# Tokens split three to one over two expert passes, with the experts' second layer in fp32

### Which function is being tuned?

```python
h = tok(x)                  # embedding, linear memory scan, 4 layers of LN -> GELU MLP (128 -> 512 -> 128), head to 64
h = h + attn0(ln(h))        # softmax(z z^T / 8) z within each sequence of 128
h = h + moe(ln(h))          # 8 experts 64 -> 256 -> 64, top 1, capacity ceil(1.25 T / 8), dropped tokens to zero
h = h + attn1(ln(h))        # 8 heads, windows of 64, relative bias
h = h + ffn(ln(h))          # router, 6 experts with three layers, top 2

def moe(x):                 # the part that the change touches most
    idx = argmax(softmax(x @ gate_w + gate_b)); pos = rank of the token within its expert
    buf[idx, pos] = x       # kept while pos < C
    hmid = relu(einsum('ecd,edf->ecf', buf, w1) + b1)
    ybuf = einsum('ecf,efd->ecd', hmid, w2) + b2
    return ybuf[idx, pos] * prob
```

### What does the change do?

1. The parts of the tokens are groups 0 to 2 and group 3, instead of two groups each. `STEPS` brings groups 0 to 2 ahead of group 3. Both passes still work on all slots.
2. The experts' second layer takes the fp32 hidden values and fp32 weights in one matmul, where before it took three fp16 matmuls of high and low halves. The fp16 copies of the hidden values (ScalarE, GpSimd) and of the weights (VectorE) go.
3. The heads' outputs are transposed and projected in fp32, without the split into halves on VectorE.
4. Of the last group's four weighted sums, two go to GpSimd.
5. The choice of the two best experts uses one multiplication less behind the softmax.
6. All four engines' orders and the list of filler matmuls are new: 127 of them, where 213 stood.

```diff
-STEPS = """0.0 0.1 1.0 1.1 2.0 2.1 3.0 3.1 0.2 0.3 1.2 1.3 2.2 2.3 3.2 3.3"""
+STEPS = """0.0 0.1 0.2 1.0 1.1 1.2 2.0 2.1 0.3 2.2 3.0 1.3 3.1 3.2 2.3 3.3"""
 WARM = """
-embed:2=21 up:0.1=2 turn:2=8 turn:3=12 prep:4=4 turn:4=3 up:4.0=7 down:5.0=1 turn:6=3 up:6.0=5
-down:9.0=3 context:0=4 fturn:0=5 gate:0=7 down:10.0=7 up:11.1=2 mid:0.3=1 out:0.2=1 down:14.0=1 out:0.5=1
-xturn:2=1 head:2=2 down:15.0=2 head:3=3 zturn:2=13 score:3=1 context:3=3 scores:0=1 fturn:3=1 keys:1=4
-gate:3=5 place:3=3 turned:2=2 slots:1.1=2 out:1.0=9 out:1.5=1 router:0=2 first:0.0=1 out:1.6=3 applied:7=1
-project:1=1 second:0.1=3 third:0.0=24 turn_a1:2=8 keys:2=3 third:0.2=1 scores:8=1 third:0.3=1 project:3=1 router:3=1
-first:3.2=2 logits:3=1 second:3.0=1 third:2.2=1 third:3.2=4 third:3.3=2
+turn:1=11 score:0=1 context:0=4 down:14.0=5 fturn:0=2 gate:0=5 fturn:1=11 place:0=1 gate:1=4 turn:15=5
+place:1=5 xturn:3=2 head:3=3 zturn:3=15 score:3=3 slots:1.0=24 mid:1.0=9 out:1.1=4 slots:1.4=2 mid:1.4=1
+third:0.2=1 second:3.0=1 logits:3=1 second:3.1=2 third:3.1=2 third:3.3=3
 """
 ORDER_PE = """
...
+gate:2 place:1 up:15.0 up:15.1 place:2 down:15.0 down:15.1 down:15.2 down:15.3 xturn:3 head:3 zturn:3 score:3 slots:0.0 slots:0.1 context:3 mid:0.0
+mid:0.1 slots:0.2 slots:0.3 out:0.0 mid:0.2 out:0.1 mid:0.3 fturn:3 out:0.2 mid:0.4 gate:3 out:0.3 mid:0.5 place:3 slots:0.4 out:0.4 mid:0.6 out:0.5
+mid:0.7 out:0.6 out:0.7 slots:1.0 mid:1.0 slots:1.1 out:1.0 slots:1.2 mid:1.1 mid:1.2 out:1.1 out:1.2 mid:1.3 slots:1.3 slots:1.4 mid:1.4 out:1.3
+mid:1.5 out:1.4 mid:1.6 turn_a1:0 out:1.5 mid:1.7 keys:0 queries:0 out:1.6 out:1.7 turn_a1:1 scores:0 scores:1 queries:1 scores:2 turned:0 keys:1
...
-    PART = [0, 0, 1, 1]
+    PART = [0, 0, 0, 1]
...
-                    signal(nc.gpsimd.tensor_tensor(hmp[:, m % 2, 1, :, :], hm[:, m % 2, :, :], hmp[:, m % 2, 0, :, :], ALU.subtract), hmp_ready, m + 1)
...
-                if what == "third" and n[1] % 2 == 1 and n[0] < NG - 1:
+                if what == "third" and n[1] % 2 == 1 and n != (NG - 1, GT - 1):
...
-                        for hidden in (hm[:, m % 2, c, :], hmp[:, m % 2, 0, c, :]):
-                            last = nc.scalar.activation(hidden, wide.bank(("em", b, e, c))[:, 0:CAP], ACT.Relu, scale=1.0 / WS16,
-                                                        bias=cols[:, R_E1 + e * EC + c:R_E1 + e * EC + c + 1])
-                        last.then_inc(wide.freed["act"], 1)
+                        nc.scalar.activation(hm[:, m % 2, c, :], wide.bank(("em", b, e, c))[:, 0:CAP], ACT.Relu, scale=1.0 / WS16,
+                                             bias=cols[:, R_E1 + e * EC + c:R_E1 + e * EC + c + 1]).then_inc(wide.freed["act"], 1)
...
-                    if g == NG - 1:
+                    if g == NG - 1 and j >= GT // 2:
...
-                            mm(bank, hmp[:, k, 0, c, s0:s1], e_w2p[:, 0, q, c, :], start=(c == 0), stop=False)
-                            mm(bank, hmp[:, k, 0, c, s0:s1], e_w2p[:, 1, q, c, :], start=False, stop=False)
-                            last = mm(bank, hmp[:, k, 1, c, s0:s1], e_w2p[:, 0, q, c, :], start=False, stop=(c == EC - 1))
+                            last = mm(bank, hm[:, k, c, s0:s1], e_w2[:, q, c, :], start=(c == 0), stop=(c == EC - 1))
...
-                    turn_rows(("oT", n))
+                    pe.wait_ge(o_ready, n + 1)
+                    turns(("oT", n), [o[:, n % 2, j, :] for j in range(GT)], W)
...
-                        mm(b, zt[:, j * P:(j + 1) * P], hi, start=False, stop=False)
-                        last = mm(b, zt[:, j * P:(j + 1) * P], lo, start=False, stop=(j == GT - 1))
+                        last = mm(b, oT[:, g % 2, j * P:(j + 1) * P], wst[0:W, C_P:C_P + W], start=False, stop=(j == GT - 1))
```

More of the change, by code:

```diff
@@ L34 @@
[L34 to L49, removed]
@@ L50 @@
-turned:14 second:1.2 applied:13 turned:15 applied:14 applied:15 third:1.0 third:1.1 turn_o:3 rows:2 third:1.2 project:3 first:2.0 router:2 first:2.1
-first:2.2 second:2.0 third:1.3 second:2.1 logits:2 rows:3 second:2.2 router:3 first:3.0 first:3.1 second:3.0 first:3.2 logits:3 third:2.0 second:3.1
-third:2.1 third:2.2 second:3.2 third:2.3 third:3.0 third:3.1 third:3.2 third:3.3
+tokens:0 tokens:1 memory:0 memory:1 embed:0 tokens:2 tokens:3 memory:2 cols:0 embed:1 turn:0 prep:4 up:0.0 embed:2 up:0.1 memory:3 turn:1 down:0.0
@@ new lines @@
+down:0.1 down:0.2 down:0.3 up:1.0 turn:2 embed:3 up:1.1 up:2.0 up:2.1 down:1.0 down:1.1 down:1.2 down:1.3 turn:3 down:2.0 down:2.1 down:2.2 up:3.0
+up:3.1 down:2.3 turn:4 down:3.0 down:3.1 down:3.2 up:4.0 up:4.1 down:3.3 down:4.0 turn:5 down:4.1 down:4.2 down:4.3 turn:6 up:5.0 up:5.1 up:6.0 up:6.1
+down:5.0 down:5.1 down:5.2 turn:7 down:5.3 turn:8 down:6.0 down:6.1 down:6.2 down:6.3 up:7.0 up:7.1 up:8.0 down:7.0 turn:9 up:8.1 turn:10 down:7.1
+down:7.2 down:7.3 up:9.0 up:9.1 down:8.0 down:8.1 down:8.2 down:8.3 up:10.0 up:10.1 down:9.0 down:9.1 down:9.2 down:9.3 turn:11 turn:12 down:10.0
@@ new lines @@
+down:10.1 down:10.2 down:10.3 up:11.0 up:11.1 up:12.0 xturn:0 up:12.1 head:0 turn:13 down:11.0 down:11.1 down:11.2 down:11.3 up:13.0 up:13.1 down:12.0
+down:12.1 down:12.2 down:12.3 down:13.0 down:13.1 down:13.2 xturn:1 down:13.3 head:1 xturn:2 turn:14 zturn:0 head:2 score:0 zturn:1 score:1 context:0
+zturn:2 context:1 score:2 up:14.0 context:2 up:14.1 down:14.0 down:14.1 fturn:0 down:14.2 down:14.3 gate:0 fturn:1 place:0 fturn:2 gate:1 turn:15
+gate:2 place:1 up:15.0 up:15.1 place:2 down:15.0 down:15.1 down:15.2 down:15.3 xturn:3 head:3 zturn:3 score:3 slots:0.0 slots:0.1 context:3 mid:0.0
@@ new lines @@
+mid:0.1 slots:0.2 slots:0.3 out:0.0 mid:0.2 out:0.1 mid:0.3 fturn:3 out:0.2 mid:0.4 gate:3 out:0.3 mid:0.5 place:3 slots:0.4 out:0.4 mid:0.6 out:0.5
+mid:0.7 out:0.6 out:0.7 slots:1.0 mid:1.0 slots:1.1 out:1.0 slots:1.2 mid:1.1 mid:1.2 out:1.1 out:1.2 mid:1.3 slots:1.3 slots:1.4 mid:1.4 out:1.3
+mid:1.5 out:1.4 mid:1.6 turn_a1:0 out:1.5 mid:1.7 keys:0 queries:0 out:1.6 out:1.7 turn_a1:1 scores:0 scores:1 queries:1 scores:2 turned:0 keys:1
+turned:1 values:0 values:1 scores:3 scores:4 turn_a1:2 scores:5 applied:0 turned:2 applied:1 keys:2 queries:2 turned:3 scores:6 scores:7 applied:2
@@ new lines @@
+applied:3 turned:4 scores:8 turned:5 applied:4 turned:6 applied:5 turned:7 turn_o:0 applied:6 applied:7 turned:8 scores:9 scores:10 turn_o:1 project:0
+turn_a1:3 scores:11 keys:3 project:1 queries:3 values:2 turned:9 values:3 scores:12 rows:0 scores:13 applied:8 router:0 applied:9 turned:10 turned:11
+scores:14 scores:15 first:0.0 applied:10 applied:11 turned:12 turned:13 logits:0 turn_o:2 applied:12 second:0.0 rows:1 project:2 router:1 applied:13
+first:1.0 first:1.1 turned:14 turned:15 logits:1 first:0.1 first:0.2 first:1.2 applied:14 second:1.0 applied:15 second:0.1 second:0.2 turn_o:3
@@ L53 @@
+second:1.1 project:3 third:0.0 third:0.1 third:0.2 rows:2 second:1.2 first:2.0 router:2 third:0.3 third:1.0 third:1.1 rows:3 third:1.2 third:1.3
+first:3.0 logits:2 first:2.1 router:3 first:3.1 first:2.2 second:3.0 second:2.0 second:2.1 second:2.2 first:3.2 logits:3 second:3.1 second:3.2
+third:2.0 third:2.1 third:2.2 third:2.3 third:3.0 third:3.1 third:3.2 third:3.3
 """
 ORDER_ACT = """
-tokens:0 tokens:1 tokens:2 tokens:3 cols:0 turn:0 prep:4 turn:1 up:0.0 up:0.1 up:1.0 up:1.1 turn:2 turn:3 up:2.0 up:2.1 up:3.0 up:3.1 turn:4 up:4.0
@@ L56 @@
[L56 to L63, removed]
@@ L64 @@
-weights:14 logits:1 first:1.0 first:1.1 second:1.0 turn_o:2 first:1.2 choice:1 turned:13 weights:15 turned:14 second:1.1 turned:15 turn_o:3 rows:2
-first:2.0 router:2 first:2.1 first:2.2 second:2.0 rows:3 logits:2 second:2.1 first:3.0 router:3 choice:2 second:3.0 first:3.1 first:3.2 logits:3
+tokens:0 tokens:1 tokens:2 tokens:3 cols:0 turn:0 prep:4 up:0.0 up:0.1 turn:1 turn:2 up:1.0 up:1.1 up:2.0 up:2.1 turn:3 up:3.0 up:3.1 turn:4 up:4.0
+up:4.1 turn:5 turn:6 up:5.0 up:5.1 up:6.0 up:6.1 turn:7 turn:8 up:7.0 up:7.1 up:8.0 turn:9 up:8.1 turn:10 up:9.0 up:9.1 up:10.0 up:10.1 turn:11
@@ new lines @@
+turn:12 up:11.0 up:11.1 xturn:0 up:12.0 up:12.1 turn:13 up:13.0 up:13.1 xturn:1 xturn:2 turn:14 zturn:0 zturn:1 score:0 score:1 zturn:2 score:2
+up:14.0 up:14.1 fturn:0 fturn:1 fturn:2 turn:15 up:15.0 up:15.1 gates:0 gates:1 gates:2 xturn:3 zturn:3 score:3 slots:0.0 slots:0.1 mid:0.0 mid:0.1
+slots:0.2 mid:0.2 slots:0.3 fturn:3 mid:0.3 mid:0.4 gates:3 slots:0.4 mid:0.5 mid:0.6 mid:0.7 slots:1.0 mid:1.0 slots:1.1 mid:1.1 slots:1.2 mid:1.2
+mid:1.3 slots:1.3 slots:1.4 mid:1.4 mid:1.5 turn_a1:0 mid:1.6 mid:1.7 keys:0 queries:0 turn_a1:1 weights:0 weights:1 queries:1 keys:1 turned:0
@@ new lines @@
+turned:1 values:0 values:1 weights:2 turn_a1:2 weights:3 turned:2 weights:4 keys:2 queries:2 turned:3 weights:5 turned:4 weights:6 turned:5 weights:7
+turned:6 turned:7 weights:8 turn_o:0 turned:8 turn_o:1 weights:9 turn_a1:3 keys:3 queries:3 turned:9 weights:10 values:2 values:3 weights:11 rows:0
```

(73 more changed lines are left out.)

28 lines of the change are left out of this document (7 added, 21 removed).

### What did one profiled run look like?

How to read it: one execution, slowest core, us unless ns; L and a number is a source line. 1 busy time by engine, 2 the same in 40 slices (tenths; PEclk the granted TensorE clock), 3 DMA queues, 4 the chain that set the end, 5 groups by cost and what they waited for, 6 DMA issues and landing times.

```text
span 343.6 us, 7251 instructions
## 1 busy us (share of the span) xinstructions
PE 302.6 (88%) x2498; PEld 202.9 (59%) x2498; DVE 236.8 (69%) x906; ACT 187.9 (55%) x354; POOL 129.0 (38%) x179
## 2 busy tenths in 40 slices
...
GB/s 46 260 155 265 1 3 2 0 2 0 2 0 3 0 2 19 91 0 14 29 38 25 9 2 2 14 50 48 42 41 16 15 2 15 2 3 1 17 0 31
DMA packets 24206, 10.87 MB, mean 32 GB/s; under 512 B 18935, under 2 KB 22759, under 8 KB 24169
## 3 DMA queue, kind: packets, MB, share of 16 engines
q1 hardware_dynamic: 22682, 8.05, 10.0%
...
## 4 chain that ended last, share of the span: by engine, by line
DVE 33%; PE 33%; POOL 11%; issue 9%; ACT 7%; DMA 6%; DVEq 0%; POOLq 0%; ACTq 0%
PE bank L1395 29%; DVE st L1006 5%; POOL expert_rows L737 4%; POOL rstd L705 4%; DVE hn L1018 3%; PE bank L1401 3%; DVE zf L1018 2%; DMA yg<-expert_outputs,idx_g 2%; DVE mv L1009 2%; POOL yg L711 2%; DVE stream L1153 2%; DMA expert_outputs<-scan_io 2%; ACT gT L835 1%; DVE shares L1381 1%; DVE zs L1030 1%
## 5 line engine op out<-in xcount | busy, mean ns | idle before, releaser
L1395 PEld LDWEIGHTS bank<-w,gT 128*128 128x128 f32 x512 | 60.5, 192 | 4.3 <-ACT gT L898 2.5
L1395 PE MATMUL bank<-w,gT 128*128 128x128 f32 x512 | 62.0, 276 | 1.0 <-ACT gT L898 0.9
L704 POOL TENSOR_SCALAR ve<-mv 128x4 f32<-128x4 f32 x36 | 9.8, 271 | 141.2 <-DVE mv L1009 140.6
L1395 PE MATMUL bank<-ones 128*128 128x512 f16 x213 | 57.6, 393 | 2.0 <-DVEq L1180 1.0
L1395 PE MATMUL bank<-work,w1p 128*128 128x512 f16 x192 | 46.3, 379 | 1.6 <-DVE work L1116 0.9
L898 ACT ACTIVATE gT<-bank,cols 128x512 f32<-128x512 f32 x64 | 39.8, 695 | 12.1 <-PE bank L1395 12.0
L705 POOL TENSOR_TENSOR rstd<-ve,neg_half 128x4 f32<-128x4 f32 x36 | 39.7, 1102 | 3.0
L889 ACT ACTIVATE work<-bank,cols 128x512 f16<-128x512 f32 x16 | 12.6, 790 | 47.6 <-PE bank L1401 47.6
L1395 PEld LDWEIGHTS bank<-ones 128*128 128x128 f16 x213 | 20.6, 101 | 22.3 <-issue 7.0
L1395 PEld LDWEIGHTS bank<-work,w1p 128*128 128x128 f16 x192 | 17.9, 98 | 22.1 <-DVE work L1116 3.3
L745 POOL TENSOR_TENSOR wst<-hm,wst 128x640 f16<-128x640 f32 x16 | 22.7, 1418 | 18.2 <-ACT wst L942 15.4
...
## 6 DMA issues: line engine op xcount, KB each, us to landing
...
```

The source lines that it names most:

```text
L1395: return nc.tensor.matmul(o_, l_, r_, start=start, stop=stop)
```

### How fast was the old version?

| | |
|---|---|
| Median of three runs | 344.9 us (344.28 to 348.42) |
| Profiled execution | 345.64 us, span 343.6 us |
| Mean granted TensorE clock | 0.981 of full speed |
| TensorE busy | 302.6 us (88%) |
| VectorE busy | 236.8 us (69%) |
| ScalarE busy | 187.9 us (55%) |
| GpSimd busy | 129.0 us (38%) |

### Did it help?

Change in run time: -4.2%.

The change makes the kernel faster: 333.98 us as the median of four runs (330.33 to 337.58) against 344.59 us before, with a ratio of 0.958 (95% interval 0.948 to 0.967). The profiled execution took 330.33 us, its span is 328.0 us. The forecast was 332 us.

What follows compares the result with a forecast made beforehand. The prediction took TensorE to bound the kernel: 344.9 - 19 (filler) - 4 (idle time) + 10 (fp32 second layer) - 1 (last sums) = 331 us, stated as 332 us because a new hole can open at the last group; range 322 to 343 us.

Steps and rivals of the forecast that it cites:

- 4 us of idle time: On TensorE, the 3.97 us of idle time behind 24 fillers, before attention on the second part's outputs, should go too.
- the last sums: At the kernel's end, the changed last sums were to give about 1 us on VectorE.
- TensorE bounds the kernel: TensorE is busy for nearly all of the span; middle and late waits chain through it, broken by token round trips to experts.
- 86 fewer fillers: On TensorE, filler falls from 213 to 127 matmuls at 0.22 us each, about 19 us less, if waits shrink with it.
- The hole at 260 to 275 us closes: Attention starts after both expert passes, with twelve tiles whose inputs are back, so TensorE's wait for the second part's outputs closes.
- The fp32 second layer costs TensorE 10 us: In the experts' second layer, 288 fp16 records (14.1 us) become 192 fp32 records of about 24 us: 10 us more.
- GpSimd's subtractions and ScalarE's second copy lie off the path: Both go with the fp16 halves, but were held to be off the path, as these engines are busy 38% and 55%.
- The feared way to a slower time: The last group's 41 us chain to its expert rows landing, only some 20 covered: 15 us exposed, clock drop, about 353 us.

### Why was the prediction right, and where its reasons were not?

**The total.** 332 us were forecast, and the kernel took 333.98 us, with 344.59 us before (ratio 0.958). The main cause of the gain is the new split and order of steps, on the condition of the fp32 second layer. With the change's code but the old split and orders, the kernel took 350.5 us (ratio 1.012). With the new split and orders but the second layer in fp16 halves, it took 348.6 us (ratio 1.006) in the better of two forms tried; no order was made for it. Neither half alone gains; both together gain 4.2%. That the sum came so close is in part luck, as misses cancel. It took off 4 us of idle time where 9.4 us went, 5.4 us too little. Against that, it took off 1 us for the last sums, which gave none, and put the heads' outputs in fp32 at nothing: their transposes and products take TensorE 2.4 + 4.4 us, where the fp16 halves took 1.6 + 1.6 us, 3.6 us more.

**"TensorE bounds the kernel" was right.** Of the 15.6 us that the span lost, 6.2 us are TensorE's busy time (302.6 to 296.4 us) and 9.4 us its idle time (41.0 to 31.6 us).

**"86 fewer fillers (matmuls of ones that nobody reads) are 19 us, if the waits shrink with them" was right, but only with its condition.** Taking 86 fillers out of the old kernel and nothing else made it slower, 354.1 us (ratio 1.021). The largest loss came where a burst had kept the clock up: behind transposes that had 13 fillers ahead of them, the granted clock was 0.56 from 200 to 212 us, where it had been 1.00, and the lag grew from 4.1 to 7.8 us. The wait for the second part's return stood as 8.25 us of idle time and cost nothing more, as its end came 8.7 us late and the lag ahead of it was 9.3 us. The granted clock behind it was 0.50, the 1.2 GHz level, until TensorE had worked on. The Trainium skill, "TensorE: Matmul & The Clock Gate", Part 1, describes the slow level as the default, which activity lifts; this trace agrees, with 0.50 at 280 to 284 us, 0.57 at 284 to 290 us and 1.00 from there. The old kernel had the same 0.50 from 274 to 278 us, behind its 3.97 us of idle time. Fillers are a mark of where waits are, and a cheap guard of the clock, not a cost to be saved.

**"The hole at 260 to 275 us closes" was right, but it was named as the only place.** Group 2's attention, which had waited behind 32 fillers and 3.97 us of idle time, now starts at 239.36 us with no wait. With the tokens split two and two under the new orders, a 6.21 us hole is back and the kernel takes 339.4 us (ratio 0.981): the split is worth about 2.3% of the old time (0.981 - 0.958), some 8 us. In the traces it is 8.7 us, of which the hole is some 5.6 us and the half clock behind it some 3.1 us. The larger part came with the rest of the new steps, orders and fillers: under the two-and-two split they bring the ratio from 1.012 to 0.981, about 3.1% or 11 us. The forecast named no place for it. The layers at the start are a likely one: with three groups in flight instead of two, matmuls on the tile of ones take 9.9 us of the first 130 us, where they took 29.1 us. How much of the 11 us is the layers alone was not measured.

**"The fp32 second layer costs TensorE 10 us" was right.** 14.1 us of busy time became 24.1 us. The price in time was less: the change's whole code under the old orders, this layer and the heads' outputs in fp32 with it, was slower by 1.2%, some 4 us.

**The step that failed: "GpSimd's subtractions and ScalarE's second copy lie off the path".** The busy shares of 38% and 55% belong to the old order, where a pass shared TensorE with layers or attention. There the change's code gained nothing in sum (350.5 us); what the lighter engines gave back against the dearer products was not separated. In the new order, little such work stands between the experts of a pass. With the fp16 layer, four ScalarE copies of 0.54 us and a subtraction stand between an expert's first layer and its second, and TensorE waits for them (for the first expert, the second layer starts 0.09 us after the subtraction's end, behind 1.78 us of idle time): with the subtractions on VectorE the two passes take 53.1 us instead of 40.2 us, with a clock of 0.73 in the first instead of 1.00. So the fp32 layer, booked as a cost of 10 us, is what the reordering stands on. The subtraction of a 128 x 640 tile took 1.40 us on GpSimd and 0.83 us on VectorE, a factor of 1.7; the Trainium skill, "GPSIMD Engine Reference", section 4.1, puts GpSimd at about twice VectorE's time for elementwise operations with two inputs, and the runs come near to that.

**"The last sums give about 1 us" failed in size.** From the first product of the last group's last layer to the last sum, it took 7.7 us before (333.56 to 341.25 us) and 8.2 us after (316.42 to 324.57 us). The timelines of the kernel after show why, VectorE first and then GpSimd:

```profile
318.77 0.56 DVE L1364 TENSOR_TENSOR shares<-bank,route 128x384 f32<-128x384 f32 x1 [0.20 <-PE bank L1378]
320.16 0.56 DVE L1364 TENSOR_TENSOR shares<-bank,route 128x384 f32<-128x384 f32 x1 [0.83 <-POOL share L743]
```

```profile
319.03 1.00 POOL L743 TENSOR_TENSOR share<-shares 128x384 f32<-128x384 f32 x1
...
321.98 0.99 POOL L743 TENSOR_TENSOR share<-shares 128x384 f32<-128x384 f32 x1
...
324.12 0.45 POOL L748 TENSOR_TENSOR w<-chosen,h 128x128 f32<-128x128 f32 x1
```

GpSimd is still summing the group before when its new share arrives, it ends last, and VectorE waits for it to free a buffer.

**The feared way to a slower time, the last group's round trip to the experts left exposed, did not come.** From the group's last add to the first transposes of its rows, 41.4 us before shrank to 34.4 us, and the first pass and 24 + 9 fillers cover its end at a full clock. A small hole is new in the second pass: 1.21 us of idle time at 221.67 us, with the clock at 0.50 from 224 to 226 us.
